# A recurrent layer's attention: transposes of three of five blocks moved into the next step

### What is the reference?

```python
h = rmsnorm(layernorm(x))                       # rows of 128
q, k, v = h @ w_q, h @ w_k, h @ w_v             # 16 heads of 64
ll = where(causal, q_window @ k_window.T, NEG)  # 128 local keys
lg = where(idx <= pos, q @ k[idx].T, NEG)       # 32 global keys
attn = softmax(concat([ll, lg]) * scale)
o = attn[:, :128] @ v_window + attn[:, 128:] @ v[idx]
s = xn + o @ w_out
out = x + s * silu(mixture_of_experts(xn) + shared_ffn(xn))
```

### Which lines change?

The transposes of blocks 2, 3 and 4 of a step are issued in the next step, after its first two scores, and the local products with V behind them, window by window in place of half by half, each behind its own copy. The global products follow after all scores. All four projections of Q and K come in one piece, and V's two projections end the step. DVE and ACT orders follow: ACT copies the three blocks ahead of the exponentials, DVE takes the first K block ahead of a reciprocal. In a sequence's first step V's second projection goes to `ob[0]`, after the output has been read from it.

```diff
@@ -1099,7 +1099,7 @@
 
                 if m < 4:
                     return (xb + ob)[m]
-                return ob[1] if beside_output else ob[m - 4]
+                return ob[5 - m] if beside_output else ob[m - 4]
 
             block = s3.enter_context(nc.Block())
 
@@ -1133,8 +1133,10 @@
                             wait(pe, o_evac, 2 * i - 5 + m)
                         elif m == 4:
                             pe.wait_ge(a_evac, i * USES + (4 if beside_output else 3))
+                        elif m == 5 and beside_output:
+                            pe.wait_ge(out_read, b * 1)
                         elif m == 5:
-                            pe.wait_ge(a_evac, i * USES + (5 if beside_output else 4))
+                            pe.wait_ge(a_evac, i * USES + 4)
                         o = project_bank(m, beside_output)
                         if m < 4:
                             w2, blk = (wq2, wk2)[m // 2], 2 * g + m % 2
@@ -1169,13 +1171,13 @@
                 def values_local(b, g):
 
                     i, par = b * G + g, g % 2
-                    pe.wait_ge(turn_evac, i * TURNS + W)
                     pe.wait_ge(a_evac, B * G * USES if isinstance(i, int) and i == B * G - 1 else (i + 2) * USES)
                     if g == 0:
                         wait(pe, out_read, b * 1)
-                    for p in range(2):
-                        wait(pe, o_evac, i * 2 + p - 1)
-                        for w in range(W):
+                    wait(pe, o_evac, i * 2)
+                    for w in range(W):
+                        pe.wait_ge(turn_evac, i * TURNS + w + 1)
+                        for p in range(2):
                             for c in (2 * p, 2 * p + 1):
                                 r0 = HD * (c % 2)
                                 pe.matmul(ob[p][r0:r0 + HD, w * P:(w + 1) * P],
@@ -1251,29 +1253,24 @@
                     scores(b, g, 0)
                     scores(b, g, 1)
                     if before_it:
+                        turn(*before_it, (2, 3, 4), True)
                         values_local(*before_it)
-                    else:
-                        project(*after_it, (0, 1))
                     scores(b, g, 2)
+                    scores(b, g, 3)
                     if before_it:
                         values_global(*before_it)
-                    scores(b, g, 3)
                     if after_it:
-                        project(*after_it, (0, 1, 2, 3) if before_it else (2, 3))
+                        project(*after_it, (0, 1, 2, 3))
                     turn(b, g, (0,), after_it)
                     if last and g == G - 1:
                         last_output(range(G - 1))
                     if beside:
                         output(b - 1, (0, 1))
                     turn(b, g, (1,), after_it)
-                    if after_it:
-                        project(*after_it, (4,), beside)
                     if beside:
                         output(b - 1, (2, 3))
-                    turn(b, g, (2,), after_it)
                     if after_it:
-                        project(*after_it, (5,), beside)
-                    turn(b, g, (3, 4), after_it)
+                        project(*after_it, (4, 5), beside)
 
                 def all_global_values():
 
@@ -1296,6 +1293,7 @@
                         step(b, g)
                 for g in range(G):
                     step(B - 1, g, last=True)
+                turn(B - 1, G - 1, (2, 3, 4), False)
                 values_local(B - 1, G - 1)
                 values_global(B - 1, G - 1)
                 last_output((G - 1,))
@@ -1388,15 +1386,13 @@
 
                 def step(b, g, first=False, last=False):
                     after_it = None if last and g == G - 1 else (b if g < G - 1 else b + 1, (g + 1) % G)
-                    parts = ((), (), ()) if first else ((("ff",), ("ff+",), ("s",)), (("1+e",), (0,), (1,)),
+                    parts = ((), (), ()) if first else ((("ff",), ("ff+",), ()), (("1+e",), (0,), (1,)),
                                                         ((2,), (3,), ("silu",)), (("s*silu",), ("x+",), ()))[g]
                     beside = g == 0 and not first
                     if g == 0:
                         wait(dve, mask_set, b * 1)
                     mask_scores(b, g, 0)
                     mask_scores(b, g, 1)
-                    if first and g == 0:
-                        take(*after_it, (0, 1))
                     if g == G - 1 and not last:
                         low_part(b + 1)
                     for part in parts[0]:
@@ -1408,14 +1404,16 @@
                     if g == G - 1 and not last:
                         dve.wait_ge(sy_read, (b * G + g) * W + W)
                         dve.tensor_copy(maskb[:, :, P:KEYS], gm_all[:, b + 1, :, :]).then_inc(mask_set, 1)
-                    if after_it and not (first and g == 0):
-                        take(*after_it, (0, 1))
+                    if after_it:
+                        take(*after_it, (0, 1, 2))
                     invert(b, g, 2)
                     if after_it:
-                        take(*after_it, (2, 3))
+                        take(*after_it, (3,))
                     for part in parts[1]:
                         finish(b - 1, part)
                     invert(b, g, 3)
+                    if beside:
+                        finish(b - 1, "s")
                     if after_it:
                         take(*after_it, (4, 5), beside)
                     for part in parts[2]:
@@ -1484,17 +1482,19 @@
                 def step(b, g, first=False, last=False):
                     if g == G - 1 and not last:
                         high_part(b + 1)
+                    before_it = None if first and g == 0 else (b if g else b - 1, (g - 1) % G)
+                    if before_it:
+                        save_turned(*before_it, (2, 3, 4))
                     exps(b, g, 0)
                     exps(b, g, 1)
-                    if not (first and g == 0):
+                    if before_it:
                         for f in range(2):
-                            save_values(b if g else b - 1, (g - 1) % G, f)
+                            save_values(*before_it, f)
                     exps(b, g, 2)
                     exps(b, g, 3)
-                    save_turned(b, g, (0, 1, 2))
+                    save_turned(b, g, (0, 1))
                     if last and g == G - 1:
                         sigmoid_part(b)
-                    save_turned(b, g, (3, 4))
                     if g == 0 and not first:
                         sigmoid_part(b - 1)
 
@@ -1510,6 +1510,7 @@
                         step(b, g)
                 for g in range(G):
                     step(B - 1, g, last=True)
+                save_turned(B - 1, G - 1, (2, 3, 4))
                 for f in range(2):
                     save_values(B - 1, G - 1, f)
```

### What does the profiler show before the change?

The page is one execution under the profiler, slowest core; times in us unless marked ns, Lnnn a source line. Parts: engine busy times, 40 slices in busy tenths (PEclk is TensorE's granted clock), DMA queues, the critical chain, the costliest instruction groups (busy, mean ns, idle before and its releaser), DMA issues.

```text
span 792.9 us, 19337 instructions
## 1 busy us (share of the span) xinstructions
PE 740.2 (93%) x6062; PEld 642.6 (81%) x6062; DVE 517.5 (65%) x2109; ACT 441.3 (56%) x1467; POOL 426.2 (54%) x539
## 2 busy tenths in 40 slices
PE   3999999997999998999999999999999999999996
PEld 2888888887999986788877877877877877877875
DVE  5977777644353635675785685686686587587584
ACT  3232333324343324786685686686686687577673
POOL 4485555544313401766566566566576476467463
PEclk9999999999999999999999999999999999999999
DMA  9810000102242301000001000000000000000001
GB/s 269 268 41 25 24 27 24 34 30 85 74 146 86 90 18 32 14 15 5 15 12 31 11 14 28 13 14 28 10 17 28 10 17 28 10 17 28 11 19 41
DMA packets 43786, 33.88 MB, mean 43 GB/s; under 512 B 3904, under 2 KB 38720, under 8 KB 43712
## 3 DMA queue, kind: packets, MB, share of 16 engines
q1 hardware_dynamic: 39040, 23.60, 10.2%
q0 software_dynamic: 4096, 8.40, 3.6%
q10 hardware_dynamic: 576, 1.05, 0.4%
HBM read 20.98 MB, written 12.06 MB: 42 GB/s over the span
## 4 chain that ended last, share of the span: by engine, by line
PE 17%; issue 14%; ACT 12%; POOL 10%; DVE 8%; POOLq 0%; DVEq 0%; ACTq 0%
ACT ex L1460 11%; PE bank L1224 7%; POOL prob L1539 6%; PE bank L1213 5%; POOL probg L1539 4%; DVE sm L1318 3%; PE bank L1163 2%; DVE nmx L1318 1%; ACT oT L1471 1%; DVE kT L1338 1%; PE bank L150 1%; PE bank L152 1%; PE bank L151 1%; DVE rec L1327 1%; PE bank L1284 0%
## 5 line engine op out<-in xcount | busy, mean ns | idle before, releaser
L1460 ACT ACTIVATE ex<-sm,nmx 128x160 f32<-128x160 f32 x512 | 211.7, 417 | 51.8 <-DVE nmx L1318 49.9
L1539 POOL TENSOR_TENSOR prob<-ex,rec 128x512 f32<-128x512 f32 x128 | 133.4, 1042 | 163.5 <-DVE rec L1327 163.2
L1318 DVE CUSTOM_DVE_ANT_0 sm<-bank,maskb 128x160 f32<-128x160 f32 x512 | 133.3, 320 | 35.5 <-PE bank L1163 17.3
L1478 ACT ACTIVATE pT<-bank 128x512 f32<-128x512 f32 x128 | 72.9, 590 | 87.5 <-PE bank L1213 87.5
L1163 PEld LDWEIGHTS bank<-kT,qT 64*128 64x128 f32 x1024 | 79.0, 186 | 24.7 <-issue 21.2
L582 ACT ACTIVATE sil<-bank 128x512 f32<-128x512 f32 x64 | 38.3, 598 | 108.4 <-PE bank L152 106.0
L1460 ACT ACTIVATION_READ_ACCUMULATOR ex<-sm,nmx 128x1 f32 x512 | 96.9, 189 | 0.0
L1163 PE MATMUL bank<-kT,qT 64*128 64x160 f32 x1024 | 96.3, 310 | 0.0
L1341 DVE COPY vv<-bank 128x512 f32<-128x512 f32 x64 | 43.5, 680 | 75.3 <-PE bank L152 75.1
L1213 PE MATMUL bank<-ident,prob 128*128 128x128 f32 x512 | 75.8, 278 | 14.6 <-POOL probg L1539 7.6
L316 POOL DMA_INDIRECT xg_dram<-xn_all,dest_all x64 | 65.1, 1018 | 29.8 <-issue 17.1
(11 more groups left out here) (217 smaller groups left out, 1681.0 us busy)
## 6 DMA issues: line engine op xcount, KB each, us to landing
xg_dram<-zeros SPq DMA_DIRECT2D x1, 2560.0 KB, 11.8
xgr<-xg_dram SPq DMA_DIRECT2D x8, 320.0 KB, 3.6
eo_dram<-late SPq DMA_DIRECT2D x8, 320.0 KB, 2.7
xn_all<-in_L_attn_x SPq DMA_DIRECT2D x8, 256.0 KB, 5.2
wge<-in_L_ffn_rg SPq DMA_DIRECT2D x8, 256.0 KB, 3.7
wue<-in_L_ffn_ru SPq DMA_DIRECT2D x8, 256.0 KB, 3.8
wde<-in_L_ffn_rd SPq DMA_DIRECT2D x8, 256.0 KB, 2.9
x_fin<-in_L_attn_x SPq DMA_DIRECT2D x8, 256.0 KB, 2.8
```

Of the source, the lines that this page charges most:

```text
L1318: t = dve.tensor_tensor_reduce(out=sm[w % 2][:, c0 + c, :], in0=o[:, c * KEYS:(c + 1) * KEYS], in1=maskb[:, w, :], scale=-1.0, scalar=BIG, ...
L1460: t = act.activation(ex[w % 2][:, c, :], sm[w % 2][:, c, :], ACT.Exp, bias=nmx[w % 2][:, c:c + 1], scale=-1.0, accum_out=ssum[w % 2][:, c: ...
L1478: act.activation(dst, o[:], ACT.Copy).then_inc(turn_evac, 1)
L1539: t = pool.tensor_tensor(dst[:, w, :, :], ex[w % 2][:, :, k0:k1], rec[w % 2][:].unsqueeze(2).to_broadcast([P, HG, k1 - k0]), ALU.mult)
```

### What were the times without the change?

| | |
|---|---|
| time, median of 3 (lowest, highest) | 795.12 us (794.31, 795.36) |
| profiled execution, its span | 794.94 us, 792.9 us |
| busy share of the span: PE, DVE, ACT, POOL | 93%, 65%, 56%, 54% |
| TensorE's granted clock, mean | 0.995 |
| an ordinary step: first scores at, next step's first scores at | 561.32 us, 574.38 us (13.06 us) |
| first exponential of that next step | 576.57 us (2.19 us into it) |
| first step of a sequence: scores at, next step's at | 540.18 us, 561.32 us (21.14 us) |

### What happened to the run time?

Run time went down by 1.0%.

The kernel after takes 786.7 us (median of 4 runs, 786.39 to 787.52), the kernel before 794.75 us beside it (4 runs, 794.31 to 795.36): 8.05 us less, ratio 0.990 with a 95% interval of 0.9883 to 0.9917. The profiled run took 786.39 us with a span of 784.3 us.

What follows compares the result with a forecast made beforehand. TensorE was taken to set the attention stage's pace. Ordinary steps 11 us plus first steps 3 us, less some overlap lost in the first step of all, gave about 13 us: 782 us, range 774 to 790 (8 in 10).

Steps and rivals of the forecast that it cites:

- The main cause: Ordinary attention step: behind the next step's first two scores, blocks 2 and 3 find their probabilities ready, so both waits go.
- The new wait: Block 4 reuses block 2's bank with no other matmul between; 0.4 to 0.5 us lost there per ordinary step.
- the two old waits: Block 2 on block 0's eviction, about 0.57 us, block 3 on GpSimd's division, 0.38 us: 0.95 us per ordinary step.
- The gain of an ordinary step: Old waits removed, block 4's new wait added: an ordinary step of 13.06 us gains about 0.45 us.
- The number of steps: The ordinary step's gain of about 0.45 us was counted for 24 steps, 11 us.
- A sequence's first steps: Output products waited 0.84 us for K's copy, now ahead of a reciprocal; perhaps 0.4 us gained, seven times, 3 us.
- The first step of all: The very first step of the attention stage loses some overlap; no size given.
- The way to a slower kernel: ScalarE's exponentials start at about 4.0 us, not 2.19; TensorE might wait every step, 0.25 us in 32 making 803 us; slower 0.09.

### Why the prediction came out as it did

**The main cause, foreseen.** The kernel became 8 us faster mainly because the transposes of blocks 2 to 4 no longer stand where their inputs come last. In the step that made them, block 2 waited for ScalarE to empty its bank and block 3 for GpSimd's division, 0.41 and 0.21 us of printed idle time in a step of 13.06 us whose pace TensorE sets; issued in the next step behind its first scores, they wait for nothing. The 20 ordinary steps of sequences 1 to 7 fell from 13.07 to 12.53 us on the mean, together 10.8 us, more than the whole 8 us. With the transposes moved and VectorE's order of before put back, the step is 12.59 us; with VectorE's new order and the transposes left in place it is 12.81 us in two steps of a sequence and 13.61 us in another, 13.03 us on the mean. So it is the move that takes the step to 12.5 us; VectorE's order alone moves the wait between blocks. The whole 8 us take both, though. The move with VectorE's order of before made the kernel 3.0 us faster (791.58 us beside 794.58 us), the new order with the transposes in place 4.0 us (790.5 us beside 794.46 us), because that order shortens a sequence's first steps, which the move alone makes longer. A longer stretch of half clock on TensorE cost the former another 1.56 us in its profiled run.

**The new wait, foreseen, its size a little too large.** Block 4 shares a bank with block 2 and was said to wait 0.4 to 0.5 us. With block 4 put behind the local products, the step fell from 12.53 to 12.23 us: 0.30 us. TensorE's own work in a step is thus 12.23 us, and the two old waits were worth 0.84 us a step, not the 0.95 us of the prediction. The gain of an ordinary step was put at 0.45 us and was 0.54 us.

**The number of steps, wrong.** The prediction gave the 0.45 us to 24 steps, 11 us; 20 steps gained 0.54 us, 10.8 us. That this term of the sum came out is luck: two errors cancel. The three ordinary steps of the first sequence took 12.55 us already and gained 0.08 us in all; the prediction took the length of a later sequence's steps for theirs. They have none of the finishing work of a sequence before them. Cutting the sigmoid's reciprocals of 0.94 us to 8 elements in the kernel before took its second and third steps from 13.07 to 12.63 us and the time to 789.25 us: those reciprocals, ahead of the softmax's last one, had made block 3's wait there. The fourth step, which has none of them, stayed at 13.11 us.

**A sequence's first steps, wrong.** They were to gain 0.4 us each, 3 us in all: the output products waited 0.84 us for K's copy, which now comes ahead of a reciprocal, and the new waits would take back a part. They lost 0.9 us in all. The term that was mis-sized is the wait for K's copy. The earlier copy took 0.3 us off it in the loop (0.84 to 0.53 us) and, in sequences 1 and 7, the 0.27 and 0.30 us that were all there was. Against that stand block 4's wait and V's second projection, which waits for the output bank to be read (0.16 us of printed idle time, 0.3 us by the starts): sequences 1 and 7 grew by 0.5 and 0.4 us.

In the loop the steps stayed at 21.2 us. There VectorE comes round its loop between V's last copy and the next sequence's first mask, and did so before the change too. These are first masks of the kernel before, in the loop (sequence 4) and in sequence 7, which no turn precedes:

```profile
542.68 0.32 DVE L1318 CUSTOM_DVE_ANT_0 sm<-bank,maskb 128x160 f32<-128x160 f32 x1 [2.78 <-issue]
...
722.45 0.32 DVE L1318 CUSTOM_DVE_ANT_0 sm<-bank,maskb 128x160 f32<-128x160 f32 x1 [1.33 <-PE bank L1163]
```

The first comes 2.5 us into its step, and nothing that the profile shows held it but VectorE's own turn; the second comes 1.1 us into its step, as soon as the scores are there. The steps took 21.1 and 19.6 us. So by these rows the turn was on the path already, at about 1.6 us a step, and the prediction had no term for it. With V's projections at the end of the step V's copies end later, the masks start 3.7 us into the next step (idle time 2.44 us), and the output still waits 0.53 us; by the steps' lengths (21.2 us in the loop, 20.0 to 20.1 us in sequences 1 and 7) the turn now costs 1.1 us. With VectorE's loop written out the five steps took 20.00 us each, the output waited for nothing, and the kernel took 781.13 us. What that would give the kernel before was not run.

**The ends, mispriced.** The first step of all was to lose some overlap, and did: TensorE idles 1.29 us there for VectorE's masks, and ran at half clock after it. It got 1.51 us shorter all the same, since its three blocks moved out of it. The last step and the end, which the prediction did not price, got 2.57 us longer: 1.93 us are the three blocks that moved in (757.00 to 758.93 us), the rest lies in ScalarE's order. ScalarE there does the sigmoid's exponential ahead of copying blocks 2 to 4, where before it had copied block 2 first, and TensorE now idles 2.07 us ahead of block 4, where before it idled 1.31 us ahead of the local products. The rows of the end after:

```profile
770.99 0.66 PE L1215 MATMUL bank<-ident,prob 128*128 128x128 f32 x4 [0.25 <-ACT pT L1476]
...
772.55 0.63 ACT L1480 ACTIVATE ef<-late 128x512 f32<-128x512 f32 x1 [1.61 <-DVE late L1349]
773.08 1.06 ACT L1476 ACTIVATE pT<-bank 128x512 f32<-128x512 f32 x2
...
773.72 0.66 PE L1215 MATMUL bank<-ident,probg 128*128 128x128 f32 x4 [2.07 <-ACT pT L1476]
```

ScalarE stands at 772.55 us with the sigmoid, whose input came late, and block 4 waits behind it. No run was made with that order changed.

**The way to a slower kernel, not taken.** The exponentials do start 1.6 us later in the step, but the divisions' results are now wanted only in the next step. The reciprocal of the fourth window could come another 0.48 us later (12.28 us into the step for 11.80 us) at a cost of 0.06 us a step.

**The sum.** Of the 13 us that were forecast 8 came. The 3 us of the first steps did not come (0.9 us lost), the end cost 2.6 us that the sum had at nothing, and the first step of all gave 1.5 us where it was to cost a little.

### What carries over to other kernels?

When the busiest engine waits for the last link of a chain through three other engines, moving that link's consumer one step of the pipeline later hides the wait; what it may cost is read from what shares the bank with it, from what now ends the step, and from the first and last step. An engine that is off the path in most steps still has a turn of its loop, which can set the one step behind it: in the kernel before, too, the step after a turn is to be read apart from one that no turn precedes. Before a gain is multiplied by a number of steps, the steps are listed by their length, the odd ones too.

### What did the runs show of the hardware that was not expected?

TensorE's clock fell to half in the first step of the stage. After an idle time of 1.29 us (for VectorE's masks) it was granted 0.50, that is 1.2 of 2.4 GHz, while the kernel before, whose projections filled that time, kept 1.00. All four profiles of kernels with the moved transposes show such a fall behind that wait. But the wait is not needed for it: the kernel before with the short reciprocals, which up to there runs like the kernel before, with the same idle times of 0.36 to 0.76 us, was granted 0.50 from 321 to 324 us, and its first step took 14.66 us for 13.16 us. So up to 1.5 us of this step is chance from run to run. Windows of the kernel after (busy us of PE, PEld, DVE, ACT, POOL, then granted clock, DMA share, GB/s):

```profile
309.00:312.00 3.00, 2.37 (x26) 1.99 (x24) 2.33 (x8) 0.00 (x0) 0.00 (x0) 1.00 0.00 0
312.00:315.00 3.00, 2.34 (x17) 1.75 (x17) 2.13 (x17) 1.88 (x9) 0.00 (x0) 0.96 0.00 0
315.00:318.00 3.00, 3.00 (x7) 2.37 (x8) 2.57 (x19) 2.84 (x15) 2.58 (x4) 0.50 0.00 0
318.00:321.00 3.00, 3.00 (x22) 2.68 (x21) 2.32 (x6) 3.00 (x13) 1.48 (x3) 0.97 0.03 5
```

The projections of Q and K took 4.38 us there (314.90 to 319.28 us) in place of 2.86 us. With VectorE's order put back the slow stretch lasted longer, 0.61 of the clock from 318 to 321 us, and they took 5.28 us, which together with the scores ahead of them accounts for most of that run's 1.56 us in this step. At the end of the kernel the same shows: both the kernel after and the one with VectorE's loop written out idle 2.07 us ahead of the last block 4, the first kept 1.00, the second was granted 0.50 at 767 to 769 us, and its local products took 3.00 us in place of 1.97 us. The Trainium skill, TensorE: Matmul & The Clock Gate, Part 1, says that the gate driven by the engine's activity has only a half and a full rate; the rows agree, with 0.50 and 1.00 where a window lies within one level.
